# Causal attention scores from two float32r halves per operand, two heads at a time on the two row halves of TensorE's array, with the attention stage's batch loop written out

**Profile.** How to read it: one execution, slowest core, us unless ns; L and a number is a source line. 1 busy time by engine, 2 the same in 40 slices (tenths; PEclk the granted TensorE clock), 3 DMA queues, 4 the chain that set the end, 5 groups by cost and what they waited for, 6 DMA issues and landing times.

```text
span 3805.8 us, 70861 instructions
## 1 busy us (share of the span) xinstructions
PE 3539.8 (93%) x24532; PEld 2949.4 (77%) x24532; DVE 2879.6 (76%) x6401; ACT 973.9 (26%) x1442; POOL 731.4 (19%) x908
## 2 busy tenths in 40 slices
PE   6888849999999999689999999999999999999997
PEld 6888824555555555489999989999999999999995
DVE  7677568888888888367787777778777777877776
ACT  2444405555555556311101100100110010011001
POOL 2434433333333333220000000000000000000000
PEclk9999959999999999789999999999999999999999
DMA  5555443434444442120000000000000000000000
GB/s 187 198 195 186 157 135 82 105 96 99 95 98 95 99 93 62 45 87 1 22 13 17 15 22 8 15 22 8 22 15 22 8 15 22 8 22 15 15 1 21
DMA packets 99495, 232.56 MB, mean 61 GB/s; under 512 B 13329, under 2 KB 53905, under 8 KB 99153
## 3 DMA queue, kind: packets, MB, share of 16 engines
q1 hardware_dynamic: 99152, 228.00, 20.6%
HBM read 153.59 MB, written 74.38 MB: 60 GB/s over the span
## 4 chain that ended last, share of the span: by engine, by line
PE 52%; DVE 4%; issue 2%; DMA 1%; DVEq 0%; ACT 0%; POOL 0%; POOLq 0%; SPq 0%
PE c_q_ps L1456 11%; PE c_q_ps L1458 11%; PE c_q_ps L1457 11%; PE c_y_ps L1507 4%; PE c_y_ps L1508 3%; PE c_y_ps L1509 3%; PE c_y_ps L1491 2%; PE c_y_ps L1486 1%; DVE c_h_res L1430 1%; PE c_x_ps L1476 1%; PE c_x_ps L1477 1%; PE c_x_ps L1478 1%; PE c_x_ps L1529 1%; PE c_x_ps L1528 1%; PE c_x_ps L1518 1%
## 5 line engine op out<-in xcount | busy, mean ns | idle before, releaser
L1456 PE MATMUL c_q_ps<-c_p_hi,c_xt_hi 128*128 128x384 f32 x2560 | 896.3, 350 | 33.1 <-issue 14.6
L1458 PE MATMUL c_q_ps<-c_p_hi,c_xt_lo 128*128 128x384 f32 x2560 | 875.9, 342 | 0.0
L1457 PE MATMUL c_q_ps<-c_p_lo,c_xt_hi 128*128 128x384 f32 x2560 | 873.0, 341 | 0.0
L713 DVE TENSOR_REDUCE b_neg_max<-b_mx_ps 128x1 f32<-128x512 f32 (+3 forms) x1536 | 685.3, 484 | 117.2 <-PE b_mx_ps L814 79.7
L680 ACT ACTIVATE b_ex<-b_st_ps 128x1024 f32<-128x1024 f32 (+1 forms) x512 | 496.6, 971 | 458.7 <-PE b_st_ps L834 448.0
L1456 PEld LDWEIGHTS c_q_ps<-c_p_hi,c_xt_hi 128*128 128x128 f32 x2560 | 490.4, 192 | 72.3 <-issue 20.1
L811 PE MATMUL b_mx_ps<-b_ks,b_qs 96*128 96x512 bf16 (+3 forms) x1536 | 428.6, 317 | 90.1 <-DVE b_consts_bf L706 29.7
L1457 PEld LDWEIGHTS c_q_ps<-c_p_lo,c_xt_hi 128*128 128x128 f32 x2560 | 490.6, 192 | 25.5
L1458 PEld LDWEIGHTS c_q_ps<-c_p_hi,c_xt_lo 128*128 128x128 f32 x2560 | 490.0, 191 | 0.0
L1280 DVE SCALAR_TENSOR_TENSOR c_qkv<-c_q_ps,c_w,c_qkv 128x384 f32<-128x384 f32 x560 | 345.4, 617 | 117.6 <-PE c_q_ps L1458 103.7
L1280 DVE SCALAR_TENSOR_TENSOR c_qkv_odd<-c_q_ps,c_w,c_qkv_odd 128x384 f32<-128x384 f32 x560 | 345.1, 616 | 109.9 <-PE c_q_ps L1458 101.4
(11 more groups left out here) (181 smaller groups left out, 5565.3 us busy)
## 6 DMA issues: line engine op xcount, KB each, us to landing
a_x_in<-x_t SPq DMA_DIRECT2D x16, 2048.0 KB, 9.5
s_pieces<-a_pieces SPq DMA_DIRECT2D x16, 1920.0 KB, 7.5
b_qs<-s_pieces SPq DMA_DIRECT2D x64, 240.0 KB
b_ks<-s_pieces SPq DMA_DIRECT2D x64, 240.0 KB
s_h<-a_h SPq DMA_DIRECT2D x16, 640.0 KB, 10.3
s_v<-a_v_out SPq DMA_DIRECT2D x16, 640.0 KB, 3.4
b_qs<-s_pieces SPq DMA_DIRECT2D x64, 160.0 KB
b_ks<-s_pieces SPq DMA_DIRECT2D x64, 160.0 KB
```

The lines of the kernel that those rows point to most:

```text
L713: last = nc.vector.tensor_reduce(neg_max[:, g % 2, j, to:to + 1], mx_bank[:, unit % 2, col:col + k1 - k0], AX.X, ALU.max, negate=True)
L1456: nc.tensor.matmul(dst, xt_hi[:, s, c, rows], p_hi[:, c, e], start=(c == 0), stop=False)
L1457: nc.tensor.matmul(dst, xt_hi[:, s, c, rows], p_lo[:, c, e], start=False, stop=False)
L1458: last = nc.tensor.matmul(dst, xt_lo[:, s, c, rows], p_hi[:, c, e], start=False, stop=(c == NC - 1))
```

**Timings so far.**

| what | value |
|---|---|
| time, median of 3 runs | 3808.94 us (3796.15 to 3812.09) |
| the profiled execution: span | 3805.8 us |
| PE (TensorE matmul) busy | 3539.8 us, 93% |
| PEld (weight load, overlaps PE) busy | 2949.4 us, 77% |
| DVE (VectorE) busy | 2879.6 us, 76% |
| ACT (ScalarE) busy | 973.9 us, 26% |
| POOL (GpSimd) busy | 731.4 us, 19% |

**Computes.**

```python
h = jnp.einsum('bhid,oi,od->bho', x, weighted_sum, weight)      # x: 16 x 512 x 256 x 4
h = jnp.concatenate([h, txt], axis=1)                            # 16 x 640 x 256
h = h + attn(layernorm(h))                                       # 16 heads of 16, causal
h = h + ffn(layernorm(h))                                        # 16 experts

def attn(x):
    Q, K, V = x @ Wq.T + bq, x @ Wk.T + bk, x @ Wv.T + bv        # split into 16 heads
    scores = einsum('bhqd,bhkd->bhqk', Q, K) / sqrt(16)
    weights = softmax(where(causal, scores, -inf))
    return einsum('bhqk,bhkd->bhqd', weights, V) ... @ Wo.T + bo
```

**Patch.** In the front stage ScalarE writes the high float32r half of q and k from the PSUM bank and VectorE the low half from the same bank; the scale of q is folded into the weights; ScalarE copies the values; GpSimd's subtractions go. In the attention stage three products of 16 rows are stacked on 48 rows (50 with the two rows of maxima), one head of a pair on array rows 0 to 63 and one on rows 64 to 127, each into a bank of its own of one three-slot ring that row scores and turned scores share. One maximum and one exponential take both heads. The causal mask of a diagonal block is four matmuls of 64 rows for two heads. ScalarE takes the projection out of PSUM and GpSimd adds it. The batch loop of the attention stage is written out.

```diff
-PARTS = 3
+PARTS = 2
 # front stage, ScalarE
-                for u in range(4):
-                    for half in range(2):
-                        nc.scalar.activation(qk[...], ring_ps[:, n % 3, 0:HALF], ACT.Identity, bias=..., scale=...)
-                    nc.scalar.copy(pieces[:, s, u, 0], qk[:, u]).then_inc(part1, 1)
-                for u in range(4):
-                    nc.scalar.copy(pieces[:, s, u, 1], rest[:, u]).then_inc(part2, 1)
+                for n in range(QK):
+                    act.wait_ge(ring_qk, QK * b + n + 1)
+                    nc.scalar.activation(pieces[:, s, u, 0, ...], ring_ps[:, n % 3, 0:HALF], ACT.Identity, bias=...).then_inc(qk_high, 1)
+                for t in range(NT):
+                    act.wait_ge(ring_v, NT * b + t + 1)
+                    nc.scalar.copy(v_out[:, s, t], ring_ps[:, (QK + t) % 3, 0:C]).then_inc(v_copied, 1)
 # front stage, VectorE
-            def values(b, s):
-                    nc.vector.tensor_copy(v_out[:, s, t], ring_ps[:, (8 + t) % 3, 0:C]).then_inc(v_copied, 1)
+            def low(b, s, n):
+                dve.wait_ge(qk_high, QK * b + n + 1)
+                nc.vector.scalar_tensor_tensor(out=pieces[:, s, u, 1, cols], in0=ring_ps[:, n % 3, 0:HALF], scalar=bias_qk[...],
+                                               in1=pieces[:, s, u, 0, cols].bitcast(F32), op0=ALU.add, op1=ALU.subtract).then_inc(qk_low, 1)
             def step(b, s, ahead):
                 transposed(b)
-                norm(b + 1, 1 - s, ahead >= 2)
-                values(b, s)
+                # statistics of b + 1 and splits of b + 2, then low(b, s, 0..7) with one split in between, then
+                normalize(b + 1, 1 - s)
 # front stage, GpSimd
-                    nc.gpsimd.tensor_tensor(rest[:, u], qk[:, u], pieces[:, s, u, 0], ALU.subtract).then_inc(rest1, 1)
-                    nc.gpsimd.tensor_tensor(pieces[:, s, u, 2], rest[:, u], pieces[:, s, u, 1], ALU.subtract).then_inc(part3, 1)
 # attention stage
-        st_bank = psum [P, 2, 2 * BANK];  mx_bank = psum [P, 2, BANK]
+        ring = psum [P, 3, 2, BANK]
-        CUTS = 5
+        CUTS = 3
-            with eng.Fori(1, B // 2 - 1) as i: ...
+            for step in range(FIRST, LAST + 1): ...
 # TensorE, row scores
-                    last = nc.tensor.matmul(mx_bank[:, unit % 2, ...], qs[0:ROWS, slot, j, ...], ks[0:ROWS, slot, j, k0:k1], ...)
-                    if diagonal:
-                        last = nc.tensor.matmul(mx_bank[...], ident_bf, consts_bf[:, 1], start=False, stop=True)
+                slot = (2 * IMAGE * step + 2 * u) % 3
+                rows_free(step, u)                       # the exponential of unit u - 2
+                    for half in range(2):
+                        rows = slice(SIDE * half, SIDE * half + STACK)
+                        last = nc.tensor.matmul(ring[:, slot, half, col:end], qs[rows, n, pair, ...], ks[rows, n, pair, k0:k1], ...)
+                    if diagonal:
+                        for half in range(2):
+                            nc.tensor.matmul(ring[:, slot, half, end - P:end], halves_bf[rows, 0, 0], halves_bf[rows, 0, 1], ...)
+                        for half in range(2):
+                            last = nc.tensor.matmul(ring[:, slot, half, end - SIDE:end], halves_bf[rows, 1, 0], halves_bf[rows, 1, 1, SIDE:P], ...)
 # TensorE, turned scores
-                        last = nc.tensor.matmul(st_bank[...], ks[0:full, slot, j, ...], qs[0:full, slot, j, ...], ...)
+                slot = (2 * IMAGE * step + 2 * u + 1) % 3
+                scores_free(step, u)                     # the maxima of unit u - 1
+                    for half in range(2):
+                        rows = slice(SIDE * half, SIDE * half + FULL)
+                        last = nc.tensor.matmul(ring[:, slot, half, ...], ks[rows, n, pair, ...], qs[rows, n, pair, ...], ...)
 # VectorE and ScalarE: both heads in one operation
-                    last = nc.vector.tensor_reduce(neg_max[:, g % 2, j, to:to + 1], mx_bank[:, unit % 2, col:col + k1 - k0], ...)
+                        last = nc.vector.tensor_reduce(neg_max[:, g % 2, pair:GH:2, to:to + 1], ring[:, slot, :, col:col + k1 - k0], ...)
-                nc.scalar.activation(ex[:, g % 2, j, ...], st_bank[:, unit, 0:WIDTH[unit]], ACT.Exp)
+                nc.scalar.activation(ex[:, g % 2, pair:GH:2, c0:c1], ring[:, ..., :, 0:c1 - c0], ACT.Exp)
```

More of the change, by code:

```diff
@@ L241, in split, with split_low @@
                 nc.vector.tensor_copy(x_hi[:, :, rows], x_in[:, s, :, rows]).then_inc(x_high, 1)
+            def split_low(b, s, t):
+                rows = slice(t * P, (t + 1) * P)
                 dve.wait_ge(x_high, 4 * b + t + 1)
@@ L244, in split, with stats_of, variance @@
                                         ALU.subtract).then_inc(x_low, 1)
[L246 to L256, removed]
+            def stats_of(b, s, t):
+                if t < NT - 1:
+                    dve.wait_ge(h_copied, 4 * b + t + 1)
+                else:
+                    dve.wait_ge(txt_loaded[s], loads(b, s))
+                nc.vector.bn_stats(stats[:, t], h[:, s, t]).then_inc(st_done, 1)
+            def variance(b):
                 dve.wait_ge(st_done, NT * (b + 1))
@@ L293, in step @@
                 if ahead >= 1:
-                    norm(b + 1, 1 - s, ahead >= 2)
-                values(b, s)
+                    stats_of(b + 1, 1 - s, NT - 1)
+                    for t in range(NT - 2):
+                        stats_of(b + 1, 1 - s, t)
+                        if ahead >= 2:
+                            split_high(b + 2, s, t)
+                            split_low(b + 2, s, t)
+                    stats_of(b + 1, 1 - s, NT - 2)
+                    variance(b + 1)
+                low(b, s, 0)
+                if ahead >= 2:
+                    split_high(b + 2, s, NT - 2)
+                low(b, s, 1)
+                low(b, s, 2)
+                if ahead >= 2:
+                    split_low(b + 2, s, NT - 2)
+                for n in range(3, QK):
+                    low(b, s, n)
+                if ahead >= 1:
+                    normalize(b + 1, 1 - s)
             for s in range(2):
@@ L323, in _ @@
             inverse_root(0)
[L324 to L330, removed]
+            with pool.Fori(1, B) as b:
+                inverse_root(b)
         @block.tensor
@@ L432, in attention_phase @@
         SLOTS = 2 * GROUPS
[L433 to L458, removed]
+        SIDE = P // 2
+        STACK = 3 * DK
+        FULL = STACK + PARTS
+        RUNS = (((0, 0, 2, 1), (2, 1, 1, 1)), ((0, 0, 1, 2), (2, 0, 1, 1)))
+        LOADS = 2 * (len(RUNS[0]) + len(RUNS[1]))
+        UNITS = 8
+        IMAGE = GROUPS * UNITS
+        HEAD_ROWS = ((NT - 1, 0, BANK, 0, NT - 1),)
+        ROWS_3 = ((3, 0, BANK, 0, 3),)
+        ROWS_2 = ((2, 0, 3 * P, 0, 2), (NT - 1, BANK, T, 3 * P, NT))
+        ROW_UNITS = ((0, HEAD_ROWS), (0, ROWS_3), (0, ROWS_2), (1, HEAD_ROWS), (1, ROWS_3), (1, ROWS_2))
+        BOTH = {6: (1, 2 * P), 7: (0, P)}
+        KT_AT = {0: 0, 2: T, 1: 2 * BANK, 3: 3 * BANK, 4: 3 * BANK + 2 * P}
+        WIDE = 15 * P
+        TURNED_UNITS = (((0, 0, BANK, 0),), ((0, BANK, T, 0), (2, 0, 3 * P, P)), ((1, 0, BANK, 0),),
+                        ((3, 0, 2 * P, 0), (4, 0, P, 2 * P)))
+        EXP_AT = ((0, BANK), (BANK, 2 * BANK), (2 * BANK, 3 * BANK), (3 * BANK, WIDE))
+        PV = {2: (0, (0, 1, 2)), 4: (1, (0, 1)), 6: (1, (2, 3, 4))}
+        TURN = {9 + 4 * t: t for t in range(NT)}
+        BACK = {10 + 4 * t: t for t in range(NT)}
+        REST = {11 + 4 * t: t for t in range(NT)}
+        OUT = {12 + 4 * t: t for t in range(NT)}
+        qs = sb("b_qs", [P, SLOTS, 2, T], F32R)
+        ks = sb("b_ks", [P, SLOTS, 2, T], F32R)
+        ex = sb("b_ex", [P, 2, GH, WIDE])
         v_in = sb("b_v_in", [P, NT, C])
@@ L556, in load_slot @@
                     src = scratch["pieces"][b, 2 * side + chunk].rearrange("c (d h) t -> c d h t", h=HPC)
-                    for row, piece, copies, count in RUNS[side]:
-                        part = src[piece:piece + count, :, first:first + GH].rearrange("c d h t -> c d (h t)")
-                        if copies > 1:
-                            part = part.broadcast_to([copies, DK, GH * T])
-                        sp.dma_start(stack[row * DK:(row + copies * count) * DK, n].rearrange("r h t -> r (h t)"), part)\
-                          .then_inc(slot_loaded[n], 16)
+                    for half in range(2):
+                        heads = slice(first + 2 * half, first + 2 * half + 2)
+                        for row, piece, copies, count in RUNS[side]:
+                            part = src[piece:piece + count, :, heads].rearrange("c d h t -> c d (h t)")
+                            if copies > 1:
+                                part = part.broadcast_to([copies, DK, 2 * T])
+                            at = SIDE * half + row * DK
```

(162 more changed lines are left out.)

497 lines of the change are left out of this document (196 added, 301 removed).

**After the run.** Run time went up by 2.1%.

| | before | after |
|---|---|---|
| median of 4 runs | 3805.45 us (3796.15 to 3812.09) | 3881.36 us (3862.60 to 3909.54) |
| ratio after / before, 95% interval | | 1.0208 (1.0161 to 1.0256) |
| profiled execution: span | 3805.8 us | 3870.4 us |
| front stage, to the last start on the first line of value matmuls | 480.2 us | 450.9 us |
| from there to the first turned scores | 98.0 us | 96.0 us |

The kernel became 2.1% slower; the forecast was 3570 us. The stages of the two profiled executions say where: the front stage gave 29.3 us, the attention stage lost 104.9 us, and the rest moved by little. The expert stage has the same code; no run here explains its 11.4 us.

What follows compares the result with a forecast made beforehand. The prediction took TensorE and VectorE to bind the attention stage together. Gains of 170 us there, 25 for loop turns, 30 in front and 15 between stages sum to 240 us, giving 3570 us, 8 in 10 between 3470 and 3700.

Steps and rivals of the forecast that it cites:

- VectorE from 13.3 to about 10.6 us a group: Attention stage: two heads per maximum save 2.1 us a group, two of five cuts dropped some 0.6 us.
- TensorE from 15.0 to 11.3 us: Attention stage: row halves running at the same time leave 9,600 of 17,920 columns a group, 3.7 us less.
- About 13.0 us a group: Attention stage: engines taking turns through one three-slot ring limit the gain to 2.7 us a group, 170 us over 64 groups.
- The loop's turns, 25 us: Attention stage: the issue idle of the loop's turns, 22.1 us in the window, goes; 25 us credited.
- The front stage, 30 us net: Front stage: the 44.4 us wait for value copies moves to ScalarE, low halves enter the projection's ring; 30 us net gain.
- The cast between the stages, 15 us: Between front and attention stages: the 15.5 us cast ahead of the first scores leaves VectorE, 15 us gain.
- The rival, halves one after the other and 17 us a group: Attention stage: halves run in turn, four masks replace one, TensorE waits in the ring; 80 us more, 3830 us; slower: 0.08.

**Why the prediction was wrong.**

The main cause of the slowdown: TensorE now waits for VectorE in nearly every group of four heads, 128.8 us in a stretch of 800 us with 46 groups. Its idle time rose from 0.7 to 3.0 us a group, its own work fell only from 15.0 to 14.4 us, and the attention stage went from 971.9 to 1076.8 us. The waits stand in two places. Row scores and turned scores share one ring of three slots, so that turned scores wait for the maxima of the unit before, while the next row scores stand in TensorE's order behind weighted values and transposes: 58.1 us. And the tail (transposes and projection of the image before) waits for operands that VectorE makes between its maxima: 70.7 us.

That the waits are the cause is shown twice. With each maximum cut to 32 columns, so that VectorE is nearly free, the kernel took 3751.32 us. With the same work in another order (weighted values and transposes right behind the row scores, the projection one unit later) it took 3760.72 us, 121 us less than the changed one and 1.1% less than the one before. That the ring's waits come from sharing the ring, and not from the order alone, is read from the kernel's waits; no run gave the row scores banks of their own.

Even in that order 190 us are missing to the forecast of 3570 us. The largest part is TensorE's own work: 13.7 us a group where 11.3 were forecast, 2.4 x 64 = 154 us.

Point by point:

- VectorE from 13.3 to about 10.6 us a group, through maxima of two heads at once: nearly right, 11.2 us, with some help: the projection's addition, 64 operations of 414 ns in the window before, left VectorE too, some 0.5 us a group that the forecast did not count. It bought nothing, since VectorE became idle 6.1 us of each group instead of 2.4.
- TensorE from 15.0 to 11.3 us, priced by the streamed columns at 0.445 ns: wrong, the largest miss. It stayed at 14.4 us. The row halves do overlap (their matmuls start about 3 ns apart, and a pair of 256 columns takes 0.12 us to the next start, as one matmul did before). But half the columns did not mean half the time: score and mask matmuls fell from 8.6 to 7.5 us a group at the 2.4 GHz level, 1.1 us where 3.7 were forecast, since a column went from 0.48 to 0.78 ns. A pair behind a wait, a change of the array's split or the short masks takes about 0.1 us more: 0.29 us for 384 columns where 0.16 us was usual. With the maxima cut to 32 columns and VectorE working 4.4 us a group, TensorE was still busy 14.2 us (about 13.1 at the full clock, an estimate), so its work could not have come near 11.3 us.
- About 13.0 us a group as what the shared ring would leave: the step that turned the sign. It allowed 1.7 us of waiting on too small a base; measured were 14.4 + 3.0 = 17.4 us. The forecast read the waits off the two engines' totals, not off the order in which TensorE issues a unit. The group of each image without tail work takes 13.7 us at the full clock, the three others 17.3 to 18.4 us on average (from the starts of the transposed maxima, one a group). Before the change it was 14.0 us with little tail work and 16.2 us with most: the loss sits where the tail is.
- The lower clock, 0.96 where it was 0.98: a part, not the cause. Groups that lie wholly at the 2.4 GHz level take 16.8 us, before 15.1 us, so they too are 1.7 us longer.
- The loop's turns, 25 us: right as far as seen. The issue idle ahead of the row scores, 22.1 us in 800 us, is gone, and writing the loop out cost nothing that the profile shows; no run changes the loop alone.
- The front stage, 30 us net: right in size, 29.3 us, and in part by luck. The value matmuls no longer wait, as forecast. What took part of it back was to be VectorE's low halves in the projection's ring; the largest wait of TensorE in this stage is now 30.3 us for ScalarE's copies of the tokens, before the token matmuls.
- The cast between the stages, 15 us: wrong, 2 us. Behind it stood the loads of the first group, for which TensorE then waited 27.2 us.
- The rival, halves one after the other and 17 us a group: its number was near (17.4), its mechanism was not. The chance of slower was set at 0.08 because waiting in the ring was thought of only together with halves that fail to overlap.

What stays open: how the 0.1 us splits between float32r weights, which take 192 ns to load where the bfloat16 weights took 98 ns, and changes of the array's split; and what the overlap of the halves alone is worth. The run with both heads on the same array rows took 4619.83 us, but at a granted clock of 0.56 in that stage; from it only an estimate comes, some 2.6 us a group.

**What to carry to other kernels.**

When two engines hand units back and forth through one ring, walk the program order of one unit and ask what stands between a consumer's input and the producer's next turn; totals per engine don't show it. A lump of unrelated work belongs right behind the piece that feeds the other engine. And price short matmuls by their start-to-start times in the trace, with the weight loads of the type that they will have, and apart from the flow those after waits, after changes of the array's split and after other short matmuls, before crediting half the columns as half the time.

**What the runs showed of the hardware.**

With all score matmuls on array rows 0 to 63, TensorE was busy 1585.92 of 1600 us, and the granted clock was 0.56 on average, mostly the 1.2 GHz level; in the changed kernel, with both halves in use and TensorE busy 662.20 of 800 us, it was 0.96. A busy engine did not mean the full clock here.
